# A graph network on one core: where a round loads the places of its value additions, and how the prologue shapes its transfers and copies

**Profiler page.** The page is one execution under the profiler, slowest core; times in us unless marked ns, Lnnn a source line. Parts: engine busy times, 40 slices in busy tenths (PEclk is TensorE's granted clock), DMA queues, the critical chain, the costliest instruction groups (busy, mean ns, idle before and its releaser), DMA issues.

```text
span 7091.4 us, 181713 instructions
## 1 busy us (share of the span) xinstructions
PE 6983.4 (98%) x53960; PEld 6425.2 (91%) x53960; DVE 6722.1 (95%) x10317; ACT 5403.2 (76%) x15726; POOL 5272.4 (74%) x5527
## 2 busy tenths in 40 slices
PE   7999999999999999999999999999999999999999
PEld 6999999999999899999999999989999999999998
DVE  8999999999999899999999999989999999999998
ACT  7777777777777677777777777767777777777776
POOL 5777777777777677777777777767777777777775
PEclk9999999999999999999999999999999999999999
DMA  2221111111121122222221112111112221112111
GB/s 66 32 32 32 32 32 32 32 33 32 32 32 32 31 32 32 32 32 32 33 32 32 32 32 32 32 30 32 32 32 32 32 33 32 32 32 32 32 32 31
DMA packets 620032, 232.56 MB, mean 33 GB/s; under 512 B 431106, under 2 KB 619055, under 8 KB 619732
## 3 DMA queue, kind: packets, MB, share of 16 engines
q1 hardware_dynamic: 444596, 186.77, 10.2%
q0 software_dynamic: 175392, 45.25, 9.7%
HBM read 225.53 MB, written 5.94 MB: 33 GB/s over the span
## 4 chain that ended last, share of the span: by engine, by line
PE 81%; DVE 12%; issue 4%; DVEq 2%; DMA 0%; ACT 0%; POOL 0%; POOLq 0%; ACTq 0%
PE ps_p L545 68%; PE ps_g L574 9%; DVE picked L956 4%; PE ps_g L592 2%; DVE zxs L979 2%; DVE zxs L983 2%; DVE hots_b L897 2%; DVEq L1004 1%; PE ps_g L590 1%; DVE masks L950 0%; DVE place_hot L1000 0%; DVE x_all L1024 0%; PE ps_p L665 0%; PE ps_p L667 0%; PE ps_p L597 0%
## 5 line engine op out<-in xcount | busy, mean ns | idle before, releaser
L449 POOL DMA_INDIRECT zxs<-h_table,src_s x5481 | 5216.4, 952 | 1730.3 <-issue 1680.7
L545 PE MATMUL ps_p<-h_split,hots_a 125*128 125x400 f32 x18792 | 3621.1, 348 | 13.3 <-ACT hots_a L713 12.5
L545 PEld LDWEIGHTS ps_p<-h_split,hots_a 125*128 125x128 f32 x18792 | 3380.9, 188 | 15.2 <-issue 6.9
L545 PE MATMUL ps_p<-h_split,hots_b 125*128 125x400 f32 x12528 | 2491.8, 351 | 0.0
L545 PEld LDWEIGHTS ps_p<-h_split,hots_b 125*128 125x128 f32 x12528 | 2230.9, 188 | 175.9 <-issue 175.0
L713 ACT ACTIVATE hots_a<-fars 125x1536 fp32r<-125x1536 f32 x783 | 1165.0, 1488 | 1567.7 <-PE ps_p L545 1567.6
L721 ACT ACTIVATE onehot<-iota,fact_s 128x32 f32<-128x32 f32 x9396 | 2069.6, 309 | 3.7 <-DMA fact_s<-x_all 3.7
L956 DVE TENSOR_TENSOR picked<-ps_p,masks 128x1200 f32<-128x1200 f32 (+1 forms) x1566 | 1870.2, 1194 | 44.0 <-issue 10.2
L704 ACT ACTIVATE fars<-code_s,rowpart_neg 125x384 f32<-125x384 f16 x3132 | 1663.0, 604 | 17.1 <-DMA code_s<-code_table 16.8
L983 DVE TENSOR_TENSOR zxs<-ps_g,zxs 128x1536 f32<-128x1536 f32 x783 | 1376.4, 1758 | 104.5 <-DMA zxs<-h_table,src_s 7.6
L970 DVE TENSOR_REDUCE zxs<-picked 128x48 f32<-128x1200 f32 x783 | 1098.8, 1403 | 80.8
(11 more groups left out here) (117 smaller groups left out, 913.0 us busy)
## 6 DMA issues: line engine op xcount, KB each, us to landing
code_s<-code_table SPq DMA_DIRECT2D x783, 156.2 KB
zxs<-h_table,src_s POOLq DMA_INDIRECT x5481
attr_s<-in_edge_attr SPq DMA_DIRECT2D x783, 48.0 KB
src_s<-in_src SPq DMA_DIRECT2D x783, 6.0 KB
fact_s<-facts_table SPq DMA_DIRECT2D x780, 9.0 KB
facts_table<-x_all SPq DMA_DIRECT2D x1, 2349.0 KB, 7.6
g_sum<-in_dst SPq DMA_DIRECT2D x1, 1566.0 KB, 6.8
h_table<-zxs SPq DMA_DIRECT2D x12, 125.0 KB
```

What stands on the lines that cost most here:

```text
L449: pool.indirect_dma_start(out=to, out_offset=None, in_=h_table, in_offset=bass.IndirectOffsetOnAxis(ap=rows[:, t:t + 1], axis=0)).then_inc ...
L545: last = mm(ps_p[:, bank, 0:PART * D], hot[:, m, k * P:(k + 1) * P], h_split[:, h, m, :], start=(m == 0 and h == 0), stop=(m == PARTS - 1 ...
```

**Old kernel.**

| | before |
|---|---|
| time, median of 3 | 7094.94 us |
| the profiled execution | 7093.21 us, span 7091.4 us |
| PE (TensorE matmul) busy | 6983.4 us, 98% |
| PEld (TensorE weight load) busy | 6425.2 us, 91% |
| DVE (VectorE) busy | 6722.1 us, 95% |
| ACT (ScalarE) busy | 5403.2 us, 76% |
| POOL (GpSimd) busy | 5272.4 us, 74% |
| granted TensorE clock, mean | 0.996 |
| PE busy in 3000 to 4000 us | 995.58 of 1000 us |
| chain that ended last | PE 81%, DVE 12%, issue 4%, DVEq 2% |

**Task.**

```python
def _nnconv(x, src, dst, edge_attr, ew, eb, rw, rb):
    W = (edge_attr @ ew + eb).reshape(edge_attr.shape[0], x.shape[1], rw.shape[1])
    xj = x[src]
    msg = jnp.einsum('ei,eio->eo', xj, W)
    agg = jax.ops.segment_sum(msg, dst, num_segments=x.shape[0])
    return agg + x @ rw + rb
...
h = jnp.maximum(_layernorm(x, axis=-1), 0.0)
for i in range(N_LAYERS - 1):
    h = jax.nn.relu(_batchnorm(_nnconv(h, src, dst, edge_attr, edge_w[i], ...), bn_gamma[i], bn_beta[i]))
h = jax.nn.relu(_nnconv(h, src, dst, edge_attr, edge_w[-1], ...))
return x + h @ pred_w + pred_b
```

**Modification.** In `x_add_step` the three places are no longer loaded ahead of the three additions, but each right ahead of its own; the waits come behind the first load. After the last round all three are still loaded ahead. In the prologue, transfers over 125 or 87 rows are cut into two, a multiple of 16 rows and the rest; the integer targets are copied to floats by ScalarE instead of VectorE; their minima and maxima over three tiles come from `tensor_tensor` instead of `tensor_reduce`, and the 18 reductions behind the transposes become 6; `ps_g` is set to zero first, and the normalised values are copied to `nodes` in 7 copies instead of 25. ScalarE makes `hots_a` of chunk 1 ahead of the one-hots of chunk 0 in layer 0. Two new semaphores (`s_ends`, `s_blank`) and the count in `tables` (`16 * (2 + ...)`) are left out of the diff below.

```diff
@@ -264,8 +265,14 @@
 
         BEHIND = 2
 
-        def ends_bank(n):
-            return ps_p[:, n // 4, n % 4 * P:(n % 4 + 1) * P]
+
+        even = lambda n: (slice(0, n - n % 16), slice(n - n % 16, n))
+        EVEN_ROWS, EVEN_BLOCK = even(ROWS), even(CBLOCK)
+
+        def ends_bank(m, k):
+
+            bank, at = (2 * m + k // 4, k % 4) if k < EB - 1 else (BANKS - 1, m)
+            return ps_p[:, bank, at * P:(at + 1) * P]
 
         def further_count(engine_type):
             return nc.values_load(further_i[0:1, 0:1], engines=(engine_type,), min_val=0,
@@ -331,13 +338,15 @@
                 sp.dma_start(code_s[j][:], code_table[c, :].to_broadcast([ROWS, PICKED * P])) \
                   .then_inc(s_codes[j], 16)
 
-            sp.dma_start(x_early, rows_of(x)).then_inc(s_x, 16)
+            for part in EVEN_ROWS:
+                sp.dma_start(x_early[part], rows_of(x)[part]).then_inc(s_x, 16)
             for j in range(SLOTS):
                 load_src(one(j), j)
-            sp.wait_ge(s_x, 16)
+            sp.wait_ge(s_x, 32)
             sp.dma_start(dst_i, dst).then_inc(s_dst, 16)
-            sp.dma_start(src_i.rearrange("b (c e) -> b c e", c=CROWS),
-                         src_rows.rearrange("(b c) e -> b c e", c=CROWS)).then_inc(s_rowsrc, 16)
+            for part in EVEN_BLOCK:
+                sp.dma_start(src_i.rearrange("b (c e) -> b c e", c=CROWS)[part],
+                             src_rows.rearrange("(b c) e -> b c e", c=CROWS)[part]).then_inc(s_rowsrc, 16)
             sp.dma_start(cols_i, src_cols).then_inc(s_rowsrc, 16)
             for j in range(SLOTS):
                 load_attr(one(j), j)
@@ -348,7 +357,8 @@
                 sp.dma_start(tile, view).then_inc(s_weights, 16)
 
             sp.wait_ge(s_rows, 1)
-            sp.dma_start(rows_of(h_table), h_rows).then_inc(s_table, 16)
+            for part in EVEN_ROWS:
+                sp.dma_start(rows_of(h_table)[part], h_rows[part]).then_inc(s_table, 16)
             sp.wait_ge(s_code, 1)
             sp.dma_start(code_table.rearrange("(b c) e -> b c e", c=CROWS),
                          code.rearrange("b (c e) -> b c e", c=CROWS)).then_inc(s_code_out, 16)
@@ -507,6 +517,7 @@
         def _(pe):
             mm = nc.tensor.matmul
             pe.wait_ge(s_const, 6)
+            pe.wait_ge(s_blank, 1)
 
             pe.wait_ge(s_rows, 1)
             def turn_over(q):
@@ -523,14 +534,14 @@
             pe.wait_ge(s_prep, 3)
             for n in range(2 * EB):
                 m, k = n // EB, n % EB
-                last = nc.tensor.transpose(ends_bank(n)[0:BLOCK, :], chunk_ends[m][:, k * BLOCK:(k + 1) * BLOCK],
+                last = nc.tensor.transpose(ends_bank(m, k)[0:BLOCK, :], chunk_ends[m][:, k * BLOCK:(k + 1) * BLOCK],
                                            ident[:])
             last.then_inc(s_ends_t, 1)
             for q in range(SLOTS, TURNS - 1):
                 turn_over(q)
             pe.wait_ge(s_prep, 6)
             for n in range(2 * EB):
-                last = mm(ends_bank(n)[:, 0:BLOCK], ones[0:BLOCK, :], ends_diag[:, n, :], start=True, stop=True)
+                last = mm(ends_bank(n // EB, n % EB)[:, 0:BLOCK], ones[0:BLOCK, :], ends_diag[:, n, :], start=True, stop=True)
             last.then_inc(s_ends_b, 1)
             turn_over(TURNS - 1)
             for layer in range(LAYERS):
@@ -682,14 +693,13 @@
             copy = lambda o, i: nc.scalar.activation(o, i, ACT.Copy)
             act.wait_ge(s_ln, 6)
             nc.scalar.activation(ln_b[:], ln_a[:], ACT.Sqrt).then_inc(s_ln_std, 1)
+            act.wait_ge(s_dst, 16)
+            copy(facts[:, :, REL], dst_i).then_inc(s_prep, 1)
             act.wait_ge(s_share, 2 + GROUPS)
             for q in range(TURNS):
                 act.wait_ge(s_turn, q + 1)
-                for g in groups(q):
-                    part = slice(g * GW, g * GW + D)
-                    last = copy(turn_nodes(q)[part].rearrange("q (p k) -> q k p", k=BCOLS),
-                                ps_g[part, q % SLOTS, 0:NB].rearrange("q (k p) -> q k p", k=BCOLS))
-                last.then_inc(s_turned, 1)
+                copy(turn_nodes(q).rearrange("q (p k) -> q k p", k=BCOLS),
+                     ps_g[0:rows(q), q % SLOTS, 0:NB].rearrange("q (k p) -> q k p", k=BCOLS)).then_inc(s_turned, 1)
             act.wait_ge(s_iota, 2)
 
             for layer in range(LAYERS):
@@ -778,11 +788,13 @@
                     act.wait_ge(s_prep, 1)
                     nc.scalar.activation(g_sum[:, 0:EARLY_G], ones[:, 0:1].to_broadcast([P, EARLY_G]), ACT.Copy,
                                          scale=0.0).then_inc(s_clear, 1)
+                    far_step(0, 1, True)
+                    hot_a_step(0, 1, True)
                     dist_step(0, 0, True)
                     onehot_step(0, 0)
-                    far_step(0, 1, True)
                 edge_step(0, 0, True)
-                hot_a_step(0, 1, True)
+                if layer > 0:
+                    hot_a_step(0, 1, True)
                 rounds(act, step)
 
                 act.wait_ge(s_whole, layer + 1)
@@ -816,7 +828,9 @@
 
             dve.sem_inc(s_xadd, 1)
 
-            dve.wait_ge(s_x, 16)
+
+            v.memset(ps_g[:, :, 0:NB], 0.0).then_inc(s_blank, 1)
+            dve.wait_ge(s_x, 32)
             wide = lambda t: t[:].unsqueeze(2).to_broadcast([ROWS, COLS, D])
             v.tensor_reduce(ln_a[:], x_early, AX.X, ALU.add).then_inc(s_ln, 1)
             dve.wait_ge(s_ln, 1)
@@ -837,24 +851,32 @@
             v.tensor_scalar(h_rows, h_rows, 0.0, None, ALU.max).then_inc(s_rows, 1)
 
 
-            dve.wait_ge(s_dst, 16)
             rel = facts[:, :, REL]
-            v.tensor_copy(rel, dst_i).then_inc(s_prep, 1)
             dve.wait_ge(s_prep, 1)
             per_run = rel.rearrange("p c (g t) -> p c g t", t=PER_G)
-            for m, op in enumerate((ALU.min, ALU.max)):
-                v.tensor_reduce(chunk_ends[m].rearrange("p (c g) -> p c g", g=GROUPS), per_run, AX.X, op) \
-                    .then_inc(s_prep, 1)
+            for t in range(1, PER_G):
+                if t > 1:
+                    dve.wait_ge(s_ends, t - 1)
+                for m, op in enumerate((ALU.min, ALU.max)):
+                    ends = chunk_ends[m].rearrange("p (c g) -> p c g", g=GROUPS)
+                    last = v.tensor_tensor(ends, per_run[:, :, :, 0] if t == 1 else ends, per_run[:, :, :, t], op)
+                    if t == PER_G - 1:
+                        last.then_inc(s_prep, 1)
+                if t < PER_G - 1:
+                    last.then_inc(s_ends, 1)
 
             by_part = (1.0 / PART, -(PART - 1) / (2.0 * PART), ALU.mult, ALU.add)
-            dve.wait_ge(s_rowsrc, 32)
+            dve.wait_ge(s_rowsrc, 48)
             v.tensor_scalar(code_f, src_i, *by_part).then_inc(s_code_steps, 1)
             dve.wait_ge(s_code_steps, 1)
             v.tensor_scalar(code, code_f, ROUND, -ROUND, ALU.add, ALU.add).then_inc(s_code, 1)
             dve.wait_ge(s_ends_t, 1)
             for m, op in enumerate((ALU.min, ALU.max)):
-                for n in range(m * EB, (m + 1) * EB):
-                    last = v.tensor_reduce(ends_col[:, n:n + 1], ends_bank(n)[0:BLOCK, :], AX.X, op)
+                for k in range(0, EB, 4):
+                    n, many = m * EB + k, min(4, EB - k)
+                    of = ps_p[0:BLOCK, 2 * m + k // 4, :].rearrange("b (n e) -> b n e", e=P) if many == 4 \
+                        else ends_bank(m, k)[0:BLOCK].unsqueeze(1)
+                    last = v.tensor_reduce(ends_col[:, n:n + many], of, AX.X, op)
                 last.then_inc(s_prep, 1)
             dve.wait_ge(s_prep, 5)
             v.tensor_tensor(
@@ -902,10 +924,13 @@
 
             dve.wait_ge(s_ends_b, 1)
             ends_flat = ends_row.rearrange("p m r -> p (m r)")
-            for n in range(0, 2 * EB, 4):
-                k = min(4, 2 * EB - n)
-                last = v.tensor_copy(ends_flat[:, n * BLOCK:(n + k) * BLOCK].rearrange("p (q c) -> p q c", q=k),
-                                     ps_p[:, n // 4, :].rearrange("p (q c) -> p q c", c=P)[:, 0:k, 0:BLOCK])
+            for m in range(2):
+                for k in range(0, EB, 4):
+                    n, many = m * EB + k, min(4, EB - k)
+                    of = ps_p[:, 2 * m + k // 4, :].rearrange("p (q c) -> p q c", c=P) if many == 4 \
+                        else ends_bank(m, k).unsqueeze(1)
+                    last = v.tensor_copy(ends_flat[:, n * BLOCK:(n + many) * BLOCK].rearrange("p (q c) -> p q c", q=many),
+                                         of[:, :, 0:BLOCK])
             last.then_inc(s_prep, 1)
             dve.wait_ge(s_prep, 7)
             low = ends_row[:, 0, :].rearrange("p (c g) -> p c g", g=GROUPS)
@@ -1013,14 +1038,14 @@
                     at = g_sum[:, bass.ds(base, CW)]
                     v.tensor_tensor(at, at, ps_g[:, j, G_FEAT], ALU.add).then_inc(s_add, 1)
 
-                def x_add_step(r, first):
-
```

(22 more changed lines are left out.)

**Estimate beforehand.** The prediction took TensorE to set the pace in the rounds, with GpSimd close behind. From 7094.94 us it took 13 us for the rounds and 9 us for the prologue, giving 7073 us, range 7054 to 7088.

**After the run.** The kernel now needs 0.86% less time.

The changed kernel takes 7032.66 us (median of 4 runs, 7030.47 to 7042.79) against 7095.87 us of the kernel before (median of 4, 7093.32 to 7098.57). The ratio is 0.9914, its 95% interval 0.9896 to 0.9931: faster by 0.9%, some three times what was forecast. The profiled span went from 7091.4 to 7032.6 us.

A forecast was written before the change was run, and what follows sets the result against it.

The forecast's parts named there:

- VectorE is through 0.2 to 0.3 us earlier: In each round, loading each place at its addition leaves one engine time, not three, behind the last load: 0.2 to 0.3 us.
- TensorE can take back at most the 30.5 us: Over all rounds, VectorE's gain counts only where TensorE waited for its product: 30.5 us recorded, part of it in the prologue.
- 13 us of it: The gain counted for the late loads in the rounds, out of at most 30.5 us of TensorE's waiting.
- the 50 to 80 us: VectorE's estimated gain over all rounds from 0.2 to 0.3 us each, before the limit of TensorE's 30.5 us.
- The prologue: 9 us forecast: Gain counted for less VectorE work and an earlier second hots_a from ScalarE, the even rows included: 9 us.
- The terms I named for VectorE, 3.4, 2 and 6 us: In the prologue VectorE loses the 3.41 us cast, some 2 us of reductions, some 6 us behind the transposes.
- The 2 us from the minima and maxima: In the prologue, VectorE's reductions of 6.74 us were to lose some 2 us.
- the 6 us behind the transposes: In the prologue, fewer VectorE instructions behind the transposes were to save some 6 us.
- the earlier hots_a: In the prologue, ScalarE makes the second hots_a earlier; its lateness held TensorE 6.50 us, but chunk 0's mask holds it next.
- The way to the other side: Loads between additions wait for draining: 0.2 us more per round, 52 us less 9, so 7138 us; slower by over 0.2%: 0.08.
- close behind TensorE: In the rounds, GpSimd was 5216.4 us busy and 1680.7 us between its gathers, 6897 us together.

**Why the prediction was wrong.**

**Measured: 63 us faster, where 22 were forecast.** The main cause is VectorE's sequencer. It loads a place in 0.30 us; with three loads in a row ahead of three additions, the third and the register instructions behind it outlasted the work that the engine still held, and the first addition started 0.16 us late. With the load at its addition, VectorE passed from the product to the next one-hots in 2.96 us instead of 3.12, TensorE's wait for the product of slot 1 fell from 0.200 to 0.019 us a round, and the average round of the three layers went from 26.46 to 26.27 us. Put alone into the old kernel, the late loads took 7051.5 us against 7092.0; with all three places loaded ahead again in the changed kernel it lost 44.1 of its 59.4 us.

**"VectorE is through 0.2 to 0.3 us earlier": right way, too large.** It was 0.16 us. I had taken two additions off the work behind the last load; but the additions still follow each other at about 0.29 us, and only the delay of the first went away. Loading just the third place late gave all of it (7032.0 us), and loading it twice cost it again and more (7126.2 us).

**"TensorE can take back at most the 30.5 us": the step that failed.** I took the idle time that the page puts down to VectorE's product, 83 waits with 30.5 us in all, as the most that the rounds could give back, and counted 13 us of it, for which no row was given; the traces show 46.8 us in 249 rounds. The kernel before waited over 0.05 us in 222 of the 225 rounds read (rounds 11 to 85 of each layer), 0.200 us on average. A sum that does not wait starts 0.07 us ahead of the modelled end of the last pick, so each wait is recorded 0.07 us too short and counts as busy for that time, and the short ones are put down to nobody. Read from the starts, the waits of the 249 rounds were 50.8 us, and 4.8 us after the change. So a busy share of 98% was no cap on the gain, and the page held a sign of it: VectorE had 12% of the chain that ended last. With 0.16 us per round over 261 rounds, 42 us would have been the sum, close to the 40.5 us of the late loads alone; even the 50 to 80 us that I worked out first and then threw away were nearer.

**The prologue: 9 us forecast, 9.6 us in the trace; that it agrees is in part luck.** The first sum came at 67.20 instead of 76.78 us. The terms I named for VectorE, 3.4, 2 and 6 us, already come to more than the 9 that I counted, and they erred. x was used 2.3 us sooner. The cast of 3.41 us did leave VectorE's path. The 2 us from the minima and maxima did not come: four `tensor_tensor` took 6.74 us, as the two reductions had. Of the 6 us behind the transposes 2.2 came: from the end of the minima and maxima to the end of the reductions of the transposes it was 7.35 us before and 5.15 after. The last 1.8 us are from the earlier hots_a: the picks of chunk 1 came 9.7 us sooner, while the masked product of chunk 0 came 7.9 us sooner. The kernel with the new prologue alone took 15.3 us less than before; the rest is in its rounds, which were 0.025 us shorter each. The Trainium skill, "DMA: Bandwidth & Descriptors", section "Why a DMA increments its semaphore by 16 and not by 1", says that a transfer uses the largest number of engines up to 16 that divides its slowest dimension on both sides; by that, 125 rows use 5, 112 rows 16 and the other 13 rows 13. The traces agree in direction: from its issue to its first use x took 9.14 - 0.75 = 8.4 us in one piece and 6.1 us in two, and from the issue of the gathered table to the first gather it was 11.5 us before and 5.3 after. No run split this from the rest of the prologue.

**The way to the other side, a load between two additions that holds the engine, did not occur.** The three additions took 0.87 us with the loads ahead and 0.86 us with the loads between them.

**GpSimd was no cap, but it is next.** I had put it close behind TensorE, with 6897 us for its gathers and the time between them. Its gathers with the gaps come to 6863 us after, and the rounds got shorter all the same. In the rounds read, VectorE's idle time ahead of a product was the same 0.105 or 0.134 us (by slot) before and after, so no product waited for a gather. But the gathers start 1.249 us apart (median), so the 21 of a round need 26.23 us, against 26.25 us of TensorE's own round without a wait and 26.27 us measured. In the third layer of the changed kernel the last gather landed as little as 0.37 us ahead of its product. With two places loaded ahead and one late, which took the same time, it was 0.17 us, and there the chain gave GpSimd 19%.

**What to carry to other kernels.**

Loads of registers are work of the sequencer, and they are free only while the engine still has something in hand: put each one behind the last operation that can be handed over without it. To judge what a wait costs, compare the starts of the instructions on both sides with the same pair in a slot that does not wait, rather than the idle time recorded for an engine whose ends are modelled. And before capping a gain by recorded idle time, look whether a round's length follows the wait: here each round was 26.25 us plus its wait, so all that shortens the wait shortens the round, until the wait is gone.

**What the runs showed of the hardware.**

A register load from on-chip memory took VectorE's sequencer 0.30 us (median of 1566). Two of them started 0.33 us apart with nothing between them, and 0.44 us apart in the rows read with one register instruction between. The Trainium skill, "DMA: Bandwidth & Descriptors", section "Latency and other measured facts", gives a floor of some 600 ns for a `tensor_load`; here it was half of that, and the measurement decides.

The one-hots that VectorE makes (hots_b) take longer when the instruction starts at a certain point of a gather of GpSimd. In the kernel before, the 56 hots_b instructions that started 0.5 to 0.6 us behind a gather's start took 0.54 us on average, the 419 that started 0.1 to 0.2 us behind it 0.35 us; in the changed kernel it was 0.54 us (179) and 0.35 us (188). The Trainium skill, "SBUF — State Buffer", section "SBUF: two separate sides", describes a pair of ports that VectorE and GpSimd take in turn, each alone and for its whole instruction. The trace shows VectorE held up by something of the gather, but not for the whole instruction: a gather took 0.94 us, and hots_b instructions that started early in it lost nothing. The measurement decides; which port or lock it is, no run shows.

In the kernel before, rounds came in groups of about 26.4 and about 26.6 us. The 48 rounds with such a long hots_b were on average longer (26.59 us) than the 201 without (26.43 us); in the changed kernel it was 26.28 us (170) against 26.25 us (79). Whether these meetings make the difference was not tried.
